# The shared list of 736 steps in a fused decoder block (selective scan, cross-attention, convolutional FFN) is put in another order

### What is the reference?

```python
# x: (8, 256, 256), ctx: (8, 256, 256); one batch element per core
def mamba(x, in_w, cw, cb, xp_w, dtp_w, dtp_b, A_log, Dp, out_w):   # E = 512 channels, N = 16 states
    xc, z = split(x @ in_w.T)
    xc = silu(causal depthwise convolution of xc, 4 taps, + cb)
    dt, Bm, Cm = split(xc @ xp_w.T, [16, 32])
    dt = softplus(dt @ dtp_w.T + dtp_b)
    A = -exp(A_log)
    h[t] = exp(dt[t] * A) * h[t-1] + (dt[t] * xc[t]) * Bm[t]        # for each channel and state
    y[t] = sum over n of h[t] * Cm[t]
    return ((y + xc * Dp) * silu(z)) @ out_w.T

for i in range(2):                       # two layers
    x = mamba(layernorm(x), ...) + x
x = layernorm(x0 + layernorm(x))
x = layernorm(x + attention(query=x, key=ctx, value=ctx, mask, 16 heads))   # softmax over 256 keys
x = layernorm(x + ffn(x))
# ffn: tokens quantised to 8 bits, weights to -1/0/1 by the mean of |w1|;
#      h = xq @ w1q.T (1024 hidden); depthwise convolution, 3 taps; silu; again quantised; @ w2q.T
```

### What was edited?

Only the literal list `ORDER` differs. It holds the same steps as before, each once, and every step has the same instructions, buffers and waits. In the lines below, among others: in visit 0 `project_z` and `copy_z` stand earlier, `project_keys` and `project_values` later, and `copy_spread` ahead of `mask_off`; in the attention of tile 1 `maximum` 4 and 5 stand earlier against `norm_2`, `quantise` and the copies of tile 0; `quantise_weights` 1 (three steps) stands later, from the attention of tile 1 to the FFN. The steps between, left out here, are moved by a few places within their visit in the same manner; from `quantise_hidden` 0 on the list is unchanged. There are no new functions.

```diff
@@ -91,127 +91,125 @@
 ORDER = [
-    ("tap_diagonals", 0, 0), ("statistics", 0), ("root", 0), ("normalise", 0), ("turn_x", 0), ("statistics", 1),
-    ("copy_hT", 0), ("root", 1), ("project_x", 0, 0), ("tap_diagonals", 0, 1), ("project_x", 0, 1), ("copy_x", 0, 0),
-    ("tap_diagonals", 0, 2), ("negative_A", 0), ("convolve", 0, 0), ("copy_x", 0, 1), ("tap_diagonals", 0, 3),
-    ("table", 0), ("convolve", 0, 1), ("table", 1), ("sum_weights", 0), ("silus", 0), ("project_rows", 0),
-    ("copy_rows", 0), ("project_dt", 0), ("normalise", 1), ("softplus", 0), ("turn_rows", 0), ("table", 2),
-    ("spread_rows", 0), ("scale_x", 0), ("b_diagonals", 0), ("turn_dtx", 0), ("mask_off",), ("copy_dtxT", 0),
-    ("copy_spread", 0), ("unit_decay", 0, 0), ("project_keys",), ("unit_input", 0, 1), ("unit_decay", 0, 1),
-    ("unit_input", 0, 2), ("turn_x", 1), ("unit_input", 0, 0), ("unit_decay", 0, 2), ("project_values",),
-    ("scan", 0, 0), ("copy_keys",), ("scan", 0, 1), ("project_z", 0), ("copy_values",), ("scan", 0, 2),
-    ("unit_decay", 0, 3), ("unit_input", 0, 4), ("unit_input", 0, 3), ("unit_decay", 0, 4), ("copy_z", 0),
-    ("unit_input", 0, 5), ("skip", 0), ("scan", 0, 3), ("copy_hT", 1), ("mean_weights", 0), ("weigh", 0, 1),
-    ("unit_decay", 0, 5), ("scan", 0, 4), ("project_x", 1, 0), ("project_x", 1, 1), ("weigh", 0, 2),
-    ("unit_decay", 0, 6), ("invert_mean", 0), ("weigh", 0, 0), ("quantise_weights", 0, 0), ("unit_decay", 0, 7),
-    ("unit_input", 0, 6), ("unit_input", 0, 7), ("add_unit", 0, 0), ("copy_x", 1, 0), ("scan", 0, 5),
...
+    ("statistics", 0), ("root", 0), ("tap_diagonals", 0, 0), ("normalise", 0), ("turn_x", 0), ("tap_diagonals", 0, 1),
+    ("copy_hT", 0), ("statistics", 1), ("project_x", 0, 0), ("root", 1), ("project_x", 0, 1), ("copy_x", 0, 0),
+    ("tap_diagonals", 0, 2), ("convolve", 0, 0), ("copy_x", 0, 1), ("tap_diagonals", 0, 3), ("negative_A", 0),
+    ("convolve", 0, 1), ("table", 0), ("table", 1), ("project_z", 0), ("sum_weights", 0), ("silus", 0),
+    ("project_rows", 0), ("normalise", 1), ("copy_rows", 0), ("project_dt", 0), ("softplus", 0), ("table", 2),
+    ("scale_x", 0), ("turn_rows", 0), ("spread_rows", 0), ("copy_z", 0), ("b_diagonals", 0), ("unit_decay", 0, 0),
+    ("turn_dtx", 0), ("copy_spread", 0), ("mask_off",), ("unit_input", 0, 1), ("copy_dtxT", 0), ("unit_decay", 0, 1),
+    ("turn_x", 1), ("unit_input", 0, 0), ("unit_input", 0, 2), ("unit_decay", 0, 2), ("project_keys",), ("scan", 0, 0),
+    ("unit_decay", 0, 3), ("scan", 0, 1), ("project_values",), ("copy_keys",), ("scan", 0, 2), ("unit_input", 0, 4),
+    ("skip", 0), ("copy_values",), ("unit_input", 0, 5), ("copy_hT", 1), ("mean_weights", 0), ("unit_input", 0, 3),
+    ("invert_mean", 0), ("unit_decay", 0, 4), ("quantise_weights", 0, 0), ("project_x", 1, 0), ("unit_decay", 0, 5),
+    ("project_x", 1, 1), ("scan", 0, 3), ("weigh", 0, 1), ("copy_x", 1, 0), ("unit_decay", 0, 6), ("scan", 0, 4),
+    ("convolve", 1, 0), ("weigh", 0, 2), ("weigh", 0, 0), ("copy_x", 1, 1), ("unit_decay", 0, 7), ("scan", 0, 5),
+    ("unit_input", 0, 7), ("add_unit", 0, 0), ("add_unit", 0, 1), ("unit_decay", 0, 8), ("unit_input", 0, 6),
...
-    ("turn_q", 1), ("add_bias", 1), ("copy_xqT", 1), ("copy_recip_rows", 0), ("project_q", 1), ("normalise_o", 0),
-    ("invert_mean", 1), ("project_o", 0), ("quantise_weights", 1, 0), ("copy_q", 1), ("scores", 1, 0), ("add_o", 0),
-    ("maximum", 1, 0), ("root_2", 0), ("maximum", 1, 1), ("scores", 1, 1), ("exps", 1, 0), ("maximum", 1, 2),
-    ("exps", 1, 1), ("maximum", 1, 3), ("turn_probs", 1, 0), ("norm_2", 0), ("exps", 1, 2), ("turn_probs", 1, 1),
-    ("quantise", 0), ("exps", 1, 3), ("turn_probs", 1, 2), ("turn_tokens", 0), ("dve_copy_probs", 1, 1),
-    ("copy_probs", 1, 0), ("turn_probs", 1, 3), ("copy_probs", 1, 2), ("scores", 1, 2), ("dve_copy_probs", 1, 3),
-    ("copy_tokens", 0), ("maximum", 1, 4), ("maximum", 1, 5), ("exps", 1, 4), ("linear_1", 0, 0), ("maximum", 1, 6),
-    ("weigh_values", 1, 0), ("exps", 1, 5), ("maximum", 1, 7), ("unscale", 0, 0), ("exps", 1, 6), ("turn_probs", 1, 4),
-    ("exps", 1, 7), ("turn_probs", 1, 5), ("dve_copy_probs", 1, 4), ("turn_probs", 1, 6), ("linear_1", 0, 1),
-    ("invert_sums", 1), ("dve_copy_probs", 1, 5), ("tap_first", 0), ("unscale", 0, 1), ("quantise_weights", 1, 1),
-    ("turn_recip", 1), ("turn_probs", 1, 7), ("copy_recip", 1), ("copy_probs", 1, 6), ("spread_recip", 1),
-    ("copy_probs", 1, 7), ("quantise_weights", 1, 2), ("middle_tap", 0, 2), ("weigh_values", 1, 1),
-    ("copy_recip_rows", 1), ("table", 12), ("normalise_o", 1), ("silu_first", 0), ("outer_taps", 0, 2),
-    ("project_o", 1), ("middle_tap", 0, 3), ("outer_taps", 0, 3), ("tap_first", 1), ("add_o", 1), ("silu_first", 1),
-    ("root_2", 1), ("silu_hidden", 0), ("turn_hidden", 0, 0), ("largest", 0, 0), ("turn_hidden", 0, 1), ("norm_2", 1),
...
+    ("add_bias", 1), ("copy_xqT", 1), ("copy_recip_rows", 0), ("project_q", 1), ("normalise_o", 0), ("project_o", 0),
+    ("copy_q", 1), ("scores", 1, 0), ("add_o", 0), ("root_2", 0), ("maximum", 1, 0), ("scores", 1, 1),
+    ("maximum", 1, 1), ("exps", 1, 0), ("maximum", 1, 2), ("exps", 1, 1), ("maximum", 1, 3), ("turn_probs", 1, 0),
+    ("maximum", 1, 4), ("exps", 1, 2), ("turn_probs", 1, 1), ("dve_copy_probs", 1, 1), ("copy_probs", 1, 0),
+    ("turn_probs", 1, 2), ("exps", 1, 3), ("maximum", 1, 5), ("scores", 1, 2), ("norm_2", 0), ("exps", 1, 4),
+    ("quantise", 0), ("copy_probs", 1, 2), ("turn_probs", 1, 3), ("exps", 1, 5), ("turn_probs", 1, 4),
+    ("dve_copy_probs", 1, 3), ("turn_tokens", 0), ("maximum", 1, 6), ("copy_tokens", 0), ("weigh_values", 1, 0),
+    ("maximum", 1, 7), ("exps", 1, 6), ("unscale", 0, 0), ("exps", 1, 7), ("linear_1", 0, 0), ("turn_probs", 1, 5),
+    ("table", 12), ("turn_probs", 1, 6), ("dve_copy_probs", 1, 4), ("turn_probs", 1, 7), ("linear_1", 0, 1),
+    ("invert_sums", 1), ("dve_copy_probs", 1, 5), ("copy_probs", 1, 6), ("turn_recip", 1), ("tap_first", 0),
+    ("unscale", 0, 1), ("copy_recip", 1), ("copy_probs", 1, 7), ("middle_tap", 0, 2), ("outer_taps", 0, 2),
+    ("spread_recip", 1), ("middle_tap", 0, 3), ("silu_first", 0), ("outer_taps", 0, 3), ("weigh_values", 1, 1),
+    ("copy_recip_rows", 1), ("normalise_o", 1), ("quantise_weights", 1, 0), ("project_o", 1), ("add_o", 1),
+    ("tap_first", 1), ("root_2", 1), ("norm_2", 1), ("silu_first", 1), ("quantise_weights", 1, 1), ("silu_hidden", 0),
+    ("turn_hidden", 0, 0), ("largest", 0, 0), ("turn_hidden", 0, 1), ("largest", 0, 1), ("quantise", 1),
+    ("turn_tokens", 1), ("scale_first",), ("copy_tokens", 1), ("quantise_weights", 1, 2), ("linear_1", 1, 0),
     ("linear_1", 1, 1), ("unscale", 1, 0), ("scale_rows", 0), ("unscale", 1, 1), ("tap", 0), ("quantise_hidden", 0, 0),
     ("middle_tap", 1, 2), ("middle_tap", 1, 3), ("outer_taps", 1, 2), ("tap", 1), ("silu_tapped", 0),
...
```

More of the change, by code:

```diff
@@ L109 @@
[L109 to L128, removed]
@@ L134 @@
[L134 to L143, removed]
@@ L154 @@
[L154 to L157, removed]
-    ("scan", 2, 11), ("add_unit", 2, 4), ("unit_decay", 2, 13), ("add_unit", 2, 5), ("add_unit", 2, 6),
@@ new lines @@
+    ("scan", 0, 6), ("project_rows", 1), ("silu_z", 0), ("table", 4), ("add_unit", 0, 3), ("scan", 0, 7),
+    ("unit_input", 0, 9), ("add_unit", 0, 4), ("scan", 0, 8), ("copy_rows", 1), ("unit_input", 0, 10),
+    ("project_dt", 1), ("scan", 0, 9), ("add_unit", 0, 5), ("weigh", 0, 7), ("softplus", 1), ("turn_rows", 1),
+    ("table", 5), ("weigh", 0, 6), ("first_exponents", 1), ("weigh", 0, 8), ("add_unit", 0, 6), ("unit_input", 0, 12),
+    ("first_decays", 1), ("add_unit", 0, 7), ("b_diagonals", 1), ("unit_decay", 0, 10), ("unit_input", 0, 11),
@@ new lines @@
+    ("add_unit", 1, 1), ("carry_over", 1, 1), ("scan", 1, 2), ("carry_over", 1, 2), ("turn_gated", 0),
+    ("unit_input", 1, 4), ("copy_gated", 0), ("scan", 1, 3), ("unit_decay", 1, 5), ("project_out", 0),
+    ("add_carry", 1, 4), ("weigh", 1, 2), ("scan", 1, 4), ("unit_decay", 1, 6), ("unit_input", 1, 5),
+    ("add_unit", 1, 2), ("add_out", 0), ("unit_decay", 1, 7), ("unit_input", 1, 6), ("statistics", 2),
+    ("add_carry", 1, 5), ("weigh", 1, 3), ("unit_decay", 1, 8), ("root", 2), ("scan", 1, 5), ("add_unit", 1, 3),
@@ new lines @@
+    ("unit_input", 1, 7), ("normalise", 2), ("scan", 1, 6), ("turn_x", 2), ("unit_input", 1, 8), ("add_carry", 1, 7),
+    ("copy_hT", 2), ("weigh", 1, 4), ("scan", 1, 7), ("unit_decay", 1, 9), ("project_x", 2, 0), ("unit_input", 1, 9),
+    ("scan", 1, 8), ("project_x", 2, 1), ("copy_x", 2, 0), ("unit_decay", 1, 10), ("add_carry", 1, 9),
+    ("convolve", 2, 0), ("unit_input", 1, 10), ("scan", 1, 9), ("copy_x", 2, 1), ("unit_decay", 1, 11),
+    ("weigh", 1, 5), ("add_unit", 1, 4), ("convolve", 2, 1), ("table", 6), ("add_carry", 1, 10), ("unit_input", 1, 12),
@@ new lines @@
+    ("scan", 1, 10), ("silus", 2), ("weigh", 1, 6), ("unit_input", 1, 13), ("project_rows", 2), ("silu_z", 1),
```

(58 more changed lines are left out.)

66 lines of the change are left out of this document (31 added, 35 removed).

### What did one profiled run look like?

The page is one execution under the profiler, slowest core; times in us unless marked ns, Lnnn a source line. Parts: engine busy times, 40 slices in busy tenths (PEclk is TensorE's granted clock), DMA queues, the critical chain, the costliest instruction groups (busy, mean ns, idle before and its releaser), DMA issues.

```text
span 214.7 us, 3852 instructions; the slowest of 8 cores (212.7 to 214.7 us)
## 1 busy us (share of the span) xinstructions
PE 182.5 (85%) x1265; PEld 138.7 (65%) x1265; DVE 164.6 (77%) x282; ACT 153.6 (72%) x448; POOL 126.2 (59%) x164
## 2 busy tenths in 40 slices
PE   1998999889788899888999677789998999968780
PEld 0584678866676887766988566567865448646540
DVE  1103679998998848999975898899786898787954
ACT  2268899989978899978989990999733287923400
POOL 7250158789998996997998797999602100010002
PEclk9999999999999999999999999999999999999996
DMA  5991299918940004600001830000000000000001
GB/s 58 286 317 68 35 232 264 342 60 260 298 154 3 0 4 91 231 0 0 3 0 33 262 128 3 0 0 3 0 0 0 3 2 5 0 0 0 3 0 49
DMA packets 7463, 17.14 MB, mean 80 GB/s; under 512 B 866, under 2 KB 4850, under 8 KB 6804
## 3 DMA queue, kind: packets, MB, share of 16 engines
q1 hardware_dynamic: 7444, 16.91, 26.8%
HBM read 16.58 MB, written 0.33 MB: 79 GB/s over the span
## 4 chain that ended last, share of the span: by engine, by line
PE 32%; ACT 20%; DVE 19%; POOL 12%; issue 10%; DMA 4%; SPq 1%; POOLq 0%; DVEq 0%; ACTq 0%
DVE state L1449 5%; POOL weighted L1866 5%; POOL u_sb L1842 5%; DMA dtw<-in_dtw 4%; PE y_ps L888 4%; ACT L1179 4%; ACT d_ps L1273 4%; PE u_ps L867 3%; ACT decay L1273 2%; DVE u_ps L1449 2%; PE bank L791 2%; PE y_ps L1012 2%; PE bank L914 2%; DVE negmax L1580 2%; PE y_ps L782 2%
## 5 line engine op out<-in xcount | busy, mean ns | idle before, releaser
L1842 POOL TENSOR_TENSOR u_sb<-dtx,b_rows 128x512 f32<-128x512 f32 x40 | 52.0, 1308 | 19.6 <-DVE b_rows L1426 11.9
L1866 POOL TENSOR_TENSOR weighted<-state,c_rows 128x512 f32<-128x512 f32 x40 | 51.4, 1299 | 3.5 <-PE y_ps L888 1.8
L1449 DVE TENSOR_TENSOR_SCAN state<-d_ps,u_sb 128x512 f32<-128x512 f32 x40 | 47.8, 1207 | 4.8 <-POOL u_sb L1854 3.4
L1273 ACT ACTIVATE d_ps<-dt,negA 128x127 f32<-128x127 f32 x160 | 48.5, 355 | 1.9 <-DVE state L1449 1.9
L888 PE MATMUL y_ps<-ident,weighted 128*128 128x128 f32 x256 | 36.0, 277 | 2.3 <-DVE weighted L1463 1.1
L1880 POOL TENSOR_TENSOR ln_rstd<-ln_var,minus_half 128x1 f32<-128x1 f32 x8 | 4.9, 616 | 53.2 <-DVE ln_var L1534 53.1
L888 PEld LDWEIGHTS y_ps<-ident,weighted 128*128 128x128 f32 x256 | 28.8, 141 | 7.1 <-POOL weighted L1866 2.8
L1449 DVE TENSOR_TENSOR_SCAN u_ps<-decay,u_ps 128x512 f32<-128x512 f32 x24 | 29.2, 1216 | 3.8 <-PE u_ps L867 2.9
L1273 ACT ACTIVATE decay<-dt,negA 128x127 f32<-128x127 f32 x96 | 30.3, 390 | 0.0
L867 PE MATMUL u_ps<-b_diag,dtxT 128*128 128x256 f32 x96 | 25.6, 389 | 3.9 <-DVE weighted L1463 2.6
L867 PEld LDWEIGHTS u_ps<-b_diag,dtxT 128*128 128x128 f32 x96 | 16.6, 190 | 8.3 <-DVE weighted L1463 3.8
...
## 6 DMA issues: line engine op xcount, KB each, us to landing
...
```

The source lines that it names most:

```text
L1273: a = nc.scalar.activation(hold(g)[0][:, e, n, 1:], dt[v % 2][:, chunk(s) + e, 1:], ACT.Exp, scale=negA[layer(v)][:, chunk(s) + e, k:k + 1])
L1449: nc.vector.tensor_tensor_scan(into, decays, u, 0.0, ALU.mult, ALU.add).then_inc(scanned, 1)
L1842: nc.gpsimd.tensor_tensor(u_sb[g % INPUTS][:, :, :, :], dtx[v % 2][:, chunk(s):chunk(s) + 2, :].unsqueeze(2).to_broadcast([P, 2, 2, W]), b ...
L1866: nc.gpsimd.tensor_tensor(weighted[g % RING][:, :, :, :], state[:, slot(s), :, :].rearrange("p (e n) l -> p e n l", e=2), c_rows[v % 2][:, ...
```

### How fast was the old version?

| quantity | value |
|---|---|
| time, median of 3 runs | 215.76 us (215.62 to 217.36) |
| profiled execution, its time | 216.38 us |
| its span, slowest core (of 212.7 to 214.7) | 214.7 us |
| TensorE busy | 182.5 us, 85% of the span |
| VectorE busy | 164.6 us, 77% |
| ScalarE busy | 153.6 us, 72% |
| GpSimd busy | 126.2 us, 59% |
| chain that ended last, by engine | PE 32%, ACT 20%, DVE 19%, POOL 12%, issue 10%, DMA 4% |

### Did it help?

Change in run time: -0.66%.

The new list takes 214.81 us (median of 15 runs, 214.50 to 215.69); the kernel before, in 15 runs beside them, 216.30 us (215.35 to 217.36). The ratio is 0.9934, 95% interval 0.9917 to 0.9951: about 1.4 us faster, or 0.66%. The profiled execution's slowest core went from a span of 214.7 us to 213.1 us.

A forecast was written before the change was run, and what follows sets the result against it. Time could change only where an engine on the chain waits for a step another order brings earlier. Gains of 1.0 + 0.8 - 0.3 + 0.8 = 2.3 us gave 213.4 us, range 210.6 to 217.2.

The forecast's parts named there:

- a better start: Start of visit 0: input issued before the key projection, z projection and its copy moved earlier; about 1.0 us won.
- an attention that no longer waits for a maximum: Attention of tile 1: VectorE takes the maximum ScalarE awaits before tile 0's norm and quantisation; about 0.8 us won.
- small shifts in the middle: Middle visits: steps moved by small amounts; 0.8 us won.
- a loss at the weight quantisation: Weight quantisation, 1.22 us a step, moves to stretches where VectorE mostly waits; 0.3 us lost on the last steps.
- the first scan gains 0.3 us: First scan of the start: about 1.9 us won by the earlier input, less 1.6 us for z projection and copy.
- from the fourth scan on 1 us is won, which the full engines behind keep: Visit 0 from the fourth scan: z projection and copy no longer stand ahead; about 1 us won and kept.
- the part of the z projection ahead of the x projection: Start, TensorE: of the z projection's 1.88 us, 0.9 us was put ahead of the x projection as a cost.
- The other side of the sum: Start: issuing the first scan's input ahead of the 1.89 us key projection was to win about 1.9 us.
- In the middle there is little to win: Between 50 and 60 us VectorE, ScalarE and GpSimd are busy 9.75 to 10.00 of 10 us, with the same work left.
- ScalarE's 0.98 us wait: Attention of tile 1: ScalarE waits 0.98 us for a maximum whose scores were ready; about 0.8 us was to be won.
- the row that the prediction names for it: Profile rows 3, cited for weight quantisation taking 1.22 us a step and moving to stretches where VectorE mostly waits.

### Why the prediction missed its size

The forecast was 213.4 us, 1.1% faster, from a better start (1.0 us), an attention that no longer waits for a maximum (0.8 us), small shifts in the middle (0.8 us) and a loss at the weight quantisation (0.3 us). The kernel became 0.66% faster (ratio 0.9934, 0.9917 to 0.9951), so the direction was right and the size too large. Two terms of the sum failed: of the start's 1.0 us 0.2 us were left, and the attention's 0.8 us were at most 0.14 us. The step that brought the gain, the opening of visit 1, was in the forecast only as part of the small shifts.

How much earlier or later a step comes is given below as the difference of two medians over the eight cores, one from a trace of each kernel, both counted from the first dt*x product of visit 0, since the landing of the first loads varies from one execution to the next.

**The main cause of the gain.** It is the opening of visit 1, where the new list plays the gate of visit 0 one scan earlier on VectorE and, to have it ready, two of visit 0's last products earlier on GpSimd, one ahead of an input, one ahead of a carry. Output projection, residual add and normalisation of layer 2 hang on that gate. VectorE before, on core 7 (scans at line 1449, gate at 1486):

```profile
58.97 1.22 DVE L1449 TENSOR_TENSOR_SCAN u_ps<-decay,u_ps 128x512 f32<-128x512 f32 x1
60.10 2.31 DVE L1449 TENSOR_TENSOR_SCAN state<-d_ps,u_sb 128x512 f32<-128x512 f32 x2
62.33 0.66 DVE L1463 TENSOR_TENSOR weighted<-u_ps,c_rows 128x512 f32<-128x512 f32 x1
62.91 0.68 DVE L1486 TENSOR_TENSOR gated<-y_ps,zs 128x512 f32<-128x512 f32 x1
```

and after, also core 7 (scans at 1447, gate at 1484):

```profile
57.31 1.22 DVE L1447 TENSOR_TENSOR_SCAN u_ps<-decay,u_ps 128x512 f32<-128x512 f32 x1
58.44 1.20 DVE L1447 TENSOR_TENSOR_SCAN state<-d_ps,u_sb 128x512 f32<-128x512 f32 x1
59.55 0.67 DVE L1461 TENSOR_TENSOR weighted<-u_ps,c_rows 128x512 f32<-128x512 f32 x1
60.60 0.69 DVE L1484 TENSOR_TENSOR gated<-y_ps,zs 128x512 f32<-128x512 f32 x1 [0.37 <-PE y_ps L886]
61.33 1.23 DVE L1447 TENSOR_TENSOR_SCAN state<-d_ps,u_sb 128x512 f32<-128x512 f32 x1
```

Three scans stand between visit 0 and the gate before, two after. Layer 2's first normalisation came 1.15 us earlier in the whole change. With only this opening put back to the old order in the new list the kernel took 216.39 us, ratio 0.9996 (0.9975 to 1.0016) to the kernel before: the gain was gone, and 1.11 us of the 1.15 us were lost. That the opening is necessary is shown; that it would be enough by itself is not. Put into the old list on VectorE and GpSimd alone it made the kernel 1.2% slower, for two reasons. ScalarE's copy of the turned gate still stood behind a decay that waited 1.97 us for the moved scan, so that the output projection started 1.3 us late; on the two cores whose clock stayed full, that was the whole loss. And on five of the eight cores TensorE, idle for 2.3 us by then, had a granted clock of 0.50 during that projection, which took up to 3.75 us instead of 1.97. With ScalarE's copy moved as well that stall was gone, but there was no gain either (ratios 1.003 and 1.0014); both runs had a mean granted clock of 0.85 to 0.87, so at full clock this stays open.

**The start: "the first scan gains 0.3 us, from the fourth scan on 1 us is won, which the full engines behind keep".** The first scan came 0.87 us earlier, more than forecast: I charged 0.9 us for the part of the z projection ahead of the x projection and 0.69 us for its copy, but the projection's share (0.94 us on core 7, as charged) was given back, 0.6 us of it by ScalarE, whose normalisation of the second tile no longer stood between its copies and the softplus: the dt*x product came at the same time as before, counted from the landing of its weights (0.05 us earlier). The other side of the sum was too large: taking the input ahead of the key projection won 1.47 us there, not 1.9. Of that the copy's 0.60 us were paid, which leaves 0.87. But the fourth scan came 0.88 us later, since the new list quantises FFN weights ahead of it, and at the last scan of visit 0 only 0.27 us were left. The step that failed is "the full engines keep it". With the new start in front of the old order, 0.2 us were left at the last scan of visit 0 and at the end, and the kernel took 216.13 us, ratio 0.999 (0.9959 to 1.0021). Engines that are busy 9.75 to 10 of 10 us are full of work in whatever order it comes. My reading is that what counts there is when the steps that open the next stage are played, here the convolution, silu and dt of the next visit on ScalarE; the dt came only 0.2 us earlier in both kernels with the new start. No run moved those steps alone.

**What the early z projection is for.** I priced it as 1.88 us moved out of one queue into another's idle time. It does more: z lies in the PSUM bank that the skip product writes next. With z copied away early, the skip product and the mean's product run right behind the values projection. With the z projection late in the new list TensorE is idle 0.88 us ahead of the skip product, waiting for z's copy, the mean's product comes 1.7 us later than in the whole change, and the kernel took 217.75 us, ratio 1.0069 (1.0025 to 1.0113). The new order behind the old start, where z is late too, won nothing (217.22 us, ratio 1.0027, 0.9999 to 1.0056).

**"In the middle there is little to win", 0.8 us of small shifts.** The number was near what the traces show for visits 0 and 1 behind the start (1.16 us in all, 0.2 us of it the start's), but it had no working behind it, and the nearness is luck. The reasoning was wrong: a busy share near 100% was taken as a proof that order is worth little. The late visits, which are laid out anew as well, lost 0.14 us: the lead of 1.16 us at the first scan of visit 2 is 1.02 us at the first maximum of tile 1. With visits 0 and 1 alone new the kernel took 214.56 us, ratio 0.9931 (0.9902 to 0.996), as fast as the whole change, and with only the later part new 216.53 us, ratio 1.0016 (0.9986 to 1.0046).

**The attention, 0.8 us.** It brought 0.14 us at most. Maximum 4 of tile 1 came 4.78 us earlier, as forecast, and ScalarE's exponentials 4 with it by 3.1 us. But maximum 6 came 0.97 us earlier where maximum 0 had come 1.02 us earlier, the last exponentials 1.6 us earlier, and the inverted sums, which end this part, 1.16 us. I took ScalarE's 0.98 us wait as time to be won, and it was not the limit. Busy times in the stretch of 168 to 180 us on core 7 (TensorE, its weight loads, VectorE, ScalarE, GpSimd), before and then after:

```profile
168.00:180.00 12.00, 11.45 (x97) 6.21 (x95) 11.39 (x29) 8.24 (x33) 0.55 (x1) 1.00 0.01 3
```

```profile
168.00:180.00 12.00, 11.20 (x107) 7.20 (x104) 10.73 (x30) 10.34 (x38) 0.55 (x1) 1.00 0.00 1
```

VectorE had 11.39 of 12 us of work. Playing the maxima first delayed the quantisation of tile 0's tokens: the reduction that begins it came 1.3 us later, and the first half of tile 0's first FFN linear 0.7 us later. The second half came 0.7 us earlier, so that most of this was made up.

**The weight quantisation, 0.3 us lost.** About right: with either order of the early visits, the new tail loses 0.2 us between the inverted sums and the last normalisation (a lead of 1.16 us becomes 0.96 us; with the early visits old, 0.04 us of lead become 0.16 us of lag). One of the steps, 1.22 us long, now runs ahead of the first peak of tile 0 and of the last tile's quantisation, but mostly inside a wait: before, VectorE was idle 0.88 us ahead of that peak. That it waits there was right, though the row that the prediction names for it shows only the length of a step.
